# A two-slot ring of key parts, the second block's keys prepared by halves, two queues for the queries, and the query split on GpSimd

**Trace summary.** The page is one execution under the profiler, slowest core; times in us unless marked ns, Lnnn a source line. Parts: engine busy times, 40 slices in busy tenths (PEclk is TensorE's granted clock), DMA queues, the critical chain, the costliest instruction groups (busy, mean ns, idle before and its releaser), DMA issues.

```text
span 121.2 us, 3107 instructions; the slowest of 8 cores (117.7 to 121.2 us)
## 1 busy us (share of the span) xinstructions
PE 102.1 (84%) x1241; PEld 55.7 (46%) x1241; DVE 68.0 (56%) x290; ACT 73.7 (61%) x90; POOL 24.9 (21%) x29
## 2 busy tenths in 40 slices
PE   5889977695944999998998999999989998875980
PEld 1144524453522536565464465465554545331660
DVE  5959956759869426654742754212490203788560
ACT  4010463329948057989988989979879999200500
POOL 8852620013493500350000350000000000022000
PEclk9999999999997559999999999999999999999997
DMA  2889300165860007043043052052340000000001
GB/s 55 135 162 267 112 0 0 30 170 119 194 190 0 5 0 175 9 84 89 5 97 81 0 112 67 0 124 54 61 117 0 0 5 0 0 5 0 0 3 51
DMA packets 7668, 7.82 MB, mean 65 GB/s; under 512 B 1108, under 2 KB 6884, under 8 KB 7652
## 3 DMA queue, kind: packets, MB, share of 16 engines
q1 hardware_dynamic: 7124, 7.20, 24.9%
q10 hardware_dynamic: 528, 0.40, 2.0%
HBM read 2.73 MB, written 0.13 MB: 24 GB/s over the span
## 4 chain that ended last, share of the span: by engine, by line
PE 48%; ACT 19%; DVE 16%; DMA 6%; POOL 4%; issue 3%; ACTq 2%; DVEq 0%; SPq 0%
ACT probs L430 16%; PE ps L571 15%; PE ps L555 10%; DMA wmod_sb<-wmod_dram 4%; PE ps L490 4%; PE ps L449 4%; PE ps L496 3%; PE ps L483 3%; PE ps L655 2%; DMA K_op<-k_parts 2%; DVE small L759 2%; POOL small L332 2%; POOL pair_root L332 1%; DVE junk L956 1%; PE ps L661 1%
## 5 line engine op out<-in xcount | busy, mean ns | idle before, releaser
L430 ACT ACTIVATE probs<-ps 128x1024 f32<-128x1024 f32 x64 | 62.1, 1022 | 12.8 <-PE ps L555 12.4
L571 PE MATMUL ps<-probs,V_op 128*32 128x256 f32 x512 | 35.9, 400 | 1.2 <-ACT probs L430 0.4
L555 PE MATMUL ps<-Q_op,K_op 32*128 32x256 f32 x512 | 24.3, 305 | 4.8 <-ACT probs L430 3.9
L555 PEld LDWEIGHTS ps<-Q_op,K_op 32*128 32x128 f32 x512 | 18.2, 187 | 19.2 <-issue 18.6
L449 PE MATMUL ps<-ones_bf 128*128 128x512 bf16 x61 | 18.5, 448 | 2.9 <-DVE ones_bf L692 1.5
L571 PEld LDWEIGHTS ps<-probs,V_op 128*32 128x32 f32 x512 | 13.7, 112 | 14.1 <-ACT probs L430 4.3
L449 PEld LDWEIGHTS ps<-ones_bf 128*128 128x128 bf16 x61 | 6.4, 112 | 11.7 <-issue 4.5
L332 POOL TENSOR_TENSOR small<-small,half 128x4 f32<-128x4 f32 (+1 forms) x5 | 4.4, 887 | 29.3 <-DVE small L738 29.3
L363 POOL TENSOR_TENSOR tail_small<-tail_small,half 128x2 f32<-128x2 f32 x1 | 0.8, 801 | 36.1 <-DVE tail_small L984 36.1
L801 DVE COPY V_op<-ps 128x256 f32<-128x256 f32 x8 | 3.4, 420 | 8.3 <-PE ps L496 8.3
L332 POOL TENSOR_TENSOR pair_root<-pair_in,half 128x8 f32<-128x8 f32 (+1 forms) x5 | 6.9, 1385 | 4.6 <-DVE pair_in L753 4.6
(11 more groups left out here) (138 smaller groups left out, 104.3 us busy)
## 6 DMA issues: line engine op xcount, KB each, us to landing
K_op<-k_parts SPq DMA_DIRECT2D x30, 128.0 KB, 2.6
x_tm<-x_dram SPq DMA_DIRECT2D x3, 256.0 KB, 6.7
Q_op<-q_parts SPq DMA_DIRECT2D x6, 64.0 KB, 2.3
x_tm<-x_dram SPq DMA_DIRECT2D x2, 128.0 KB, 3.9
wmod_sb<-wmod_dram SPq DMA_DIRECT2D x1, 256.0 KB, 7.1
w_att_sb<-w_att_dram SPq DMA_DIRECT2D x1, 192.0 KB, 6.6
wg_f<-wgt_dram SPq DMA_DIRECT2D x1, 192.0 KB, 2.9
wu_f<-wut_dram SPq DMA_DIRECT2D x1, 192.0 KB, 3.0
```

The lines of the kernel that those rows point to most:

```text
L430: act.activation(probs[:, j % PROBS, :], score_slot(j), ACT.Exp).then_inc(S["exped"], 1)
L555: ins = pe.matmul(score_slot(2 * pair + i // 2)[:, i % 2, QT * k:QT * (k + 1)], K_op[rows, b, g, P * (t + k):P * (t + k + 1)], Q_op[rows, ...
L571: ins = pe.matmul(sums(g)[32 * i:32 * (i + 1), :], V_op[:, kt, VW * h:VW * h + 32], probs[:, (2 * pair + i // 2) % PROBS, at:at + QT], sta ...
```

**Old kernel.**

| What | us |
|---|---|
| Time, median of 3 runs | 124.12 (122.6 to 124.53) |
| The profiled execution's own time | 123.84 |
| Its span on the slowest core, core 3 | 121.2 |
| Spans of the other seven cores | 117.7 to 119.4 |
| ScalarE busy; exp (L430), 64 of them | 73.7; 62.1 |
| ScalarE idle ahead of L430, ended by scores | 12.4 |
| TensorE busy; VectorE; GpSimd | 102.1; 68.0; 24.9 |
| Scaling of two tiles by the logarithm (L767 to L771), 17.30 to 18.05 | 0.75 |
| One evacuation of transposes (L782) | 0.42 |
| Query split on VectorE (L862, L864), 22.16 to 22.90 | 0.74 |
| First score (L555) starts; the two matmuls ahead of it (L618) start | 26.63; 26.11 |

**Task.**

```python
h = _layernorm(x) * (1 + ca) + sa                    # x: (1, 2048, 128)
# log map of h at mu: sp = clip(h[1:], -8, 8); x0 = sqrt(1 + sum(sp^2) + EPS)
# d = arccosh(x0); dirv = y + xy * mu; dn = sqrt(inner(dirv, dirv))
v = d * dirv / (dn + EPS)
q, k, vv = v @ Wq.T, v @ Wk.T, v @ Wv.T              # 16 heads of 8
g_x = metric(tanh(tanh((h - mu) @ W1.T + b1) @ W2.T + b2) * 0.1)
at = softmax((q * g_x) @ k.T / sqrt(8))              # per head, over 2048 keys
out = _project_static(_project_static(mu) + (at @ vv) @ Wo.T * 0.1)
x = x + ga * out
x = x + gb * ffn(_layernorm(x) * (1 + cb) + sb)      # silu(gate) * up, hidden 384
```

**Change tried.** Five parts. (1) `k_parts` shrinks from four blocks of 512 to a ring of two slots of 256; its constant rows are set once at the start, and the two memsets of 1536 columns on GpSimd go. Before VectorE writes a slot again it waits for the loads of half n-2. (2) Halves 2 and 3 are prepared as two groups of two tiles, with logarithms taken ahead of steps 7 and 10 where there was one ahead of step 6 (j=10 is the first step of pair 5). (3) GpSimd splits the scaled queries. (4) The loads of the first keys and the queries are spread otherwise over the queues of SyncE and ScalarE; the first half's keys of group 0 go in one DMA. (5) Only the columns of `V_op` that must be one are set, and the FFN weights are loaded after the keys of half 3.

```diff
-LOG_AT = {6: 1, 20: 2, 36: 3}
+LOG_AT = {7: 2, 10: 3, 20: 4, 36: 6}
+STARTS = (0, 1, 2, 3, 4, 6)
...
-        k_parts = sb("k_parts", [P, NB, KS, BT], F32R)
+        k_parts = sb("k_parts", [P, 2, KS, QT], F32R)
...
-            return slice(2 * n, 2 * n + (2 if n < 2 else TPB))
+            return slice(2 * n, 2 * n + (2 if n < TPB else TPB))
...
+            load_k(sp, 0, 0)
+            load_k(sp, 0, 1)
             sp.wait_ge(S["q_hi"], 1)
             sp.wait_ge(S["q_low"], 1)
-            load_q(sp, 0)
+            load_q(sp, 0, 0)
             sp.wait_ge(S["shift_ready"], 1)
             sp.dma_start(plain(Q_op[ONE:P:RT, :, 0, :]), plain(shift_one)).then_inc(S["shift_in"], 16)
+            load_k(sp, 0, 2)
             for g in range(2, NG):
-                load_q(sp, g)
-                load_k(sp, 0, g)
+                load_q(sp, g, 0)
+                load_q(sp, g, 1)
+                if g == 2:
+                    load_k(sp, 0, 3)
...
-            power(RSTD_1, rstd[:, tiles(2)], vare[:, tiles(2)], mhalf[:, 0:TPB])
+            power(RSTD_C, rstd[:, tiles(2)], vare[:, tiles(2)], mhalf[:, 0:2])
+            pool.wait_ge(S["qg_ready"], 1)
+            pool.tensor_copy(q_parts[:, 0, :], qg[:, :]).then_inc(S["q_hi"], 1)
+            pool.wait_ge(S["q_hi"], 1)
+            pool.tensor_tensor(q_parts[:, 1, :], qg[:, :], plain(q_parts[:, 0, :]), ALU.subtract).then_inc(S["q_low"], 1)
             pool.memset(plain(shift_none), 0.0).then_inc(S["none_ready"], 1)
-            first_root(2, TPB)
-            pair_of_roots(2, TPB)
-            pool.memset(plain(k_parts[:, 1:NB, ONE, :]), 1.0).then_inc(S["parts_set"], 1)
-            pool.memset(plain(k_parts[:, 1:NB, ONE + 1, :]), 0.0).then_inc(S["parts_set"], 1)
+            power(RSTD_D, rstd[:, tiles(3)], vare[:, tiles(3)], mhalf[:, 0:2])
+            for n in (2, 3):
+                first_root(n, 2)
+                pair_of_roots(n, 2)
...
-            load_q(act, 1)
-            load_k(act, 0, 1)
+            load_q(act, 0, 1)
+            load_q(act, 1, 0)
+            load_q(act, 1, 1)
...
             def split_keys(n):
+                for g in range(NG):
+                    dve.wait_ge(K_loaded[n - 2][g], 16)
...
+            normal(2)
+            normalise_and_clip(2, RSTD_C)
             k_low(1, bank(4)[:, 0:QT])
             keep_values(1, bank(5)[:, 0:QT])
+            for t in numbers(tiles(3)):
+                statistics(t)
+            moments(tiles(3))
+            squares(2)
+            normal(3)
+            distance(2)
+            normalise_and_clip(3, RSTD_D)
+            to_log(2)
+            squares(3)
+            factor(2)
             dve.wait_ge(x_in[4], 16)
             for t in numbers(tiles(4)):
                 statistics(t)
-            distance(2)
+            distance(3)
             dve.wait_ge(x_in[6], 16)
             for t in numbers(tiles(6)):
                 statistics(t)
-            to_log(2)
-            factor(2)
+            to_log(3)
+            factor(3)
             moments(slice(2 * TPB, NT))
 
             for n in range(2, HALVES, 2):
                 following = n + 2 if n + 2 < HALVES else 0
                 keep_transposes(n, bank_of(TRANSPOSES, n))
```

More of the change, by code:

```diff
@@ L62 @@
         INSERT_AT[_pair] = (_what, _n)
-LOG_AT = {6: 1, 20: 2, 36: 3}
[L66 to L69, removed]
+LOG_AT = {7: 2, 10: 3, 20: 4, 36: 6}
+STARTS = (0, 1, 2, 3, 4, 6)
+(RSTD_A, RSTD_B, Y0_A, Y0_B, PAIR_A, PAIR_B, RSTD_C, RSTD_D, Y0_C, PAIR_C, Y0_D, PAIR_D,
+ RSTD_REST, Y0_E, PAIR_E, Y0_F, PAIR_F) = range(1, 18)
+Y0_OF = dict(zip(STARTS, (Y0_A, Y0_B, Y0_C, Y0_D, Y0_E, Y0_F)))
+PAIR_OF = dict(zip(STARTS, (PAIR_A, PAIR_B, PAIR_C, PAIR_D, PAIR_E, PAIR_F)))
+LOG_OF = {n: i + 1 for i, n in enumerate(STARTS)}
 def row_of(h):
@@ L211, in build @@
         gated glu_done down_ps y_ready y_stored tail epow_in epow_out flag_in flag_ps flag_ready warm
-        num_placed den_placed shift_loaded max_scores max_taken max_T shift_in parts_set first_ones none_ready unshifted""".split()
+        num_placed den_placed shift_loaded max_scores max_taken max_T shift_in first_ones none_ready unshifted""".split()
         S = {n: sem(n) for n in names}
@@ L239, in load_k, with load_q @@
             b, of = tokens(n)
[L240 to L245, removed]
+            eng.dma_start(plain(K_op[:, b, g, of]), plain(k_parts[rows_of(g), n % 2, :, :])).then_inc(K_loaded[n][g], 16)
+        def load_q(eng, g, r):
+            eng.dma_start(plain(Q_op[r:P:KS, g, :, :]), plain(q_parts[rows_of(g), :, :])).then_inc(Q_loaded[g], 16)
         block = ctx.enter_context(nc.Block())
@@ L252, in load_x @@
             def load_x(n):
-                sp.dma_start(x_tm[:, tiles(n), :], x[:, tiles(n), :]).then_inc(x_in[n], 16)
+                of = slice(2 * n, 2 * n + (2 if n < 2 else TPB))
+                sp.dma_start(x_tm[:, of, :], x[:, of, :]).then_inc(x_in[n], 16)
             load_x(0)
@@ L266, in _ @@
             sp.dma_start(wmod_sb[:, 2 * D:6 * D], wmod[:, 2 * D:6 * D]).then_inc(S["wmod_rest"], 16)
-            def load_part(n, of):
-                sp.dma_start(plain(K_op[n:P:KS, 0, 0, of]), plain(k_parts[rows_of(0), 0, n, of])).then_inc(K_loaded[0][0], 16)
-            first = slice(0, QT)
             sp.wait_ge(S["first_ones"], 2)
-            load_part(ONE, first)
-            load_part(ONE + 1, first)
             sp.wait_ge(S["Q_zero"], 1)
             sp.wait_ge(S["k_hi"], 1)
-            load_part(0, first)
             sp.wait_ge(S["k_low"], 1)
-            load_part(1, first)
+            load_k(sp, 0, 0)
+            load_k(sp, 0, 1)
             sp.wait_ge(S["q_hi"], 1)
             sp.wait_ge(S["q_low"], 1)
-            load_q(sp, 0)
+            load_q(sp, 0, 0)
             sp.wait_ge(S["shift_ready"], 1)
             sp.dma_start(plain(Q_op[ONE:P:RT, :, 0, :]), plain(shift_one)).then_inc(S["shift_in"], 16)
+            load_k(sp, 0, 2)
             for g in range(2, NG):
-                load_q(sp, g)
-                load_k(sp, 0, g)
[L289 to L296, removed]
+                load_q(sp, g, 0)
+                load_q(sp, g, 1)
+                if g == 2:
+                    load_k(sp, 0, 3)
+            for n in range(1, HALVES):
                 sp.wait_ge(S["k_hi"], n + 1)
@@ L300, in _ @@
                     load_k(sp, n, g)
+                if n == 3:
+                    for dst, src in ((wg_i, wgt), (wu_i, wut), (wd_i, wdt)):
+                        sp.dma_start(dst, src).then_inc(S["ffn_in"], 16)
             def attend(p):
@@ L324, in _ @@
             pool.memset(mhalf[:, :], -0.5).then_inc(S["const_ready"], 1)
-            pool.memset(plain(k_parts[:, 0, ONE, :]), 1.0).then_inc(S["first_ones"], 1)
-            pool.memset(plain(k_parts[:, 0, ONE + 1, :]), 0.0).then_inc(S["first_ones"], 1)
-            pool.memset(V_op[:, :, :], 1.0).then_inc(S["ones_ready"], 1)
+            pool.memset(V_op[:, :, 0:H * VW].rearrange("p t (h w) -> p t h w", h=H)[:, :, :, DH:VW], 1.0)\
+                .then_inc(S["ones_ready"], 1)
+            pool.memset(plain(k_parts[:, :, ONE, :]), 1.0).then_inc(S["first_ones"], 1)
+            pool.memset(plain(k_parts[:, :, ONE + 1, :]), 0.0).then_inc(S["first_ones"], 1)
+            pool.memset(V_op[:, :, H * VW:], 1.0).then_inc(S["ones_ready"], 1)
             pool.wait_ge(S["const_ready"], 2)
@@ L397, in k_hi @@
             def k_hi(n, of):
-                b, at = tokens(n)
                 act.wait_ge(S["k_ps"], n + 1)
-                act.activation(k_parts[:, b, 0, at], of, ACT.Identity).then_inc(S["k_hi"], 1)
+                act.activation(k_parts[:, n, 0, :], of, ACT.Identity).then_inc(S["k_hi"], 1)
             log_of(0)
@@ L413, in _ @@
             act.wait_ge(S["Q_zero"], 1)
-            act.wait_ge(S["first_ones"], 2)
-            act.wait_ge(S["k_low"], 1)
             act.wait_ge(S["q_hi"], 1)
             act.wait_ge(S["q_low"], 1)
-            act.wait_ge(S["k_hi"], 1)
-            load_q(act, 1)
-            load_k(act, 0, 1)
+            load_q(act, 0, 1)
+            load_q(act, 1, 0)
+            load_q(act, 1, 1)
             act.wait_ge(S["rest_ps"], 1)
@@ L427, in attend @@
                     if p == 0 and j in LOG_AT:
-                        log_of(2 * LOG_AT[j])
+                        log_of(LOG_AT[j])
                     act.wait_ge(S["scores"], STEPS // 2 * p + j // 2 + 1)
@@ L539, in score @@
                 if p == 0:
-                    pe.wait_ge(K_loaded[half][g], 16 * KS if half == 0 and g == 0 else 16)
+                    pe.wait_ge(K_loaded[half][g], 16)
                 if pair:
@@ L784, in k_low @@
             def k_low(n, of):
-                b, at = tokens(n)
                 dve.wait_ge(S["k_hi"], n + 1)
-                dve.tensor_tensor(k_parts[:, b, 1, at], of, plain(k_parts[:, b, 0, at]), ALU.subtract)\
+                dve.tensor_tensor(k_parts[:, n % 2, 1, :], of, plain(k_parts[:, n % 2, 0, :]), ALU.subtract)\
                     .then_inc(S["k_low"], 1)
```

(33 more changed lines are left out.)

**After the run.** Slower: a run takes 2.8% more time than it did.

The changed kernel took 127.24 us (median of 4 runs, 126.98 to 127.46) against 124.22 us for the kernel before (4 runs, 122.6 to 124.53): a ratio of 1.028, with a 95% interval of 1.015 to 1.041. It is slower, clear of the noise; that it is slower by over 2% is likely and not certain. The forecast was 123.8 us. Medians here are over all executions, ratios and intervals over those in which neither die of the chip was slowed.

The account below looks back on a forecast made before the run. It took the second block's preparation, not ScalarE's exp, to bound the attention's beginning. Of 0.3 to 0.8 us won at pair 5, half clock leaves 0.3 us net, with little else moving: 123.8 us, range 122.1 to 125.4.

Parts of the forecast that it names:

- The wait up to pair 5: Second block's preparation: two stalls become one of 4 us, score of pair 5 at 40.7 against 40.97, 0.3 to 0.8 us won.
- the first stall: Before step seven, which started at 35.05 behind the logarithm after six steps ended at 33.3; removed, ten steps run to about 37.3.
- VectorE's queue from the logarithm to the evacuated transposes: Half 2's evacuation behind all of half 3: 6.2 us from the logarithm at 34.4, to 40.6.
- The clock behind the gap: TensorE's gap from 36.8 to 40.7 should bring half clock on, maybe keep it later, giving back some of pair 5's gain.
- the net gain: At pair 5: 0.3 us left of the 0.3 to 0.8 us won, after the half clock gives some back.
- the way to the other side: Half clock, begun later, also covers pairs 6 and 7 and costs 1.5 us: 125.6 us; no chance of its own given.
- Later blocks keep their pace: Blocks after the second: no change, since the ring's waits are for loads issued some 8 us earlier.
- The start: Ahead of the attention little moves: GpSimd's split frees 0.74 us of VectorE, which then waits anyway; first score again at 26.6.

**Why the prediction was wrong.**

**The main cause.** The kernel took 127.2 us, and not some 121, because VectorE, which works in program order, evacuates the transposes of half 2 only behind all its work for half 3. TensorE then stands idle for 3.70 us in one piece ahead of the score of pair 5, and on the slowest core it runs at 1.2 GHz until the scores of pair 6 are done. With the second block prepared as one group of four tiles again, and the ring, the query split and the queues kept, the kernel took 121.1 us. With a delay on VectorE then put in front of that evacuation alone, which left TensorE idle for 3.2 us there, it took 126.5 us. Against the 124.2 us of the kernel before, this cause more than takes back what the ring saves, and makes about 1.5 of the 3.0 us that were lost; the other half lies in late starts and is open (see the start, below).

**The wait up to pair 5: right.** The forecast was that the first stall goes and the second grows, so that pair 5 gains 0.3 to 0.8 us. Measured from the first exp, pair 5 came after 14.4 us against 14.8, 0.5 us sooner. VectorE's queue from the logarithm to the evacuated transposes was put at 6.2 us and took 5.96 (36.22 to 42.18 on core 6).

**The clock behind the gap: the step that failed.** The prediction took 0.3 us as the net gain, on the ground that the lower clock would come in both kernels and that the new gap "may keep it later", which it priced at some tenths of a microsecond. The case in which it also covers the pairs behind was named as the way to the other side, at 125.6 us, which lies outside the stated range of 122.1 to 125.4. That case came, on every core: from pair 5 to pair 7 the cores took 6.2 to 6.7 us, against 4.8 to 5.9 before and 4.9 at full clock. So between these pairs the lower level cost 1.7 us (6.6 against 4.9 us in the median), where it cost 0.5 before (5.3 against 4.8 at full clock without the ring): 1.3 us lost there, where the forecast gave back 0.5 at most. The kernel before had two idle stretches of 1.8 and 1.6 us. On its slowest core the clock fell in the second, at 38.1 us, and part of its low time was over when pair 5's score started at 40.97: 3.9 us were left. In the changed kernel it fell near the end of the one long gap, on its slowest core at 41.1 us with the score at 42.33, and 5.6 us were left, all of them on work that exp waits for. On two of its cores it fell 0.9 us behind the gap and lasted 3.4 us instead of 6.8, and these too took 6.2 us from pair 5 to pair 7. The gap did not even have to be as long as this: in a kernel with the group of four and a smaller delay, one core with gaps of 1.5 and 1.3 us kept its clock and took 72.65 us from the first to the last exp; another lost it behind its gap of 1.5 us, for 6.8 us, and took 74.67.

The Trainium skill, "TensorE: Matmul & The Clock Gate", section "What's actually happening", says that the low clock is the default state and that activity releases it, and that the moment of the switch depends on where the first matmul falls against a free-running watch, so that it varies from run to run. The traces agree in that cores with the same program differ: around the gap of 3.7 us of the changed kernel the clock fell anywhere from 1.7 us before its end to 0.9 us behind it.

**A gain that was not counted, and thrown away.** The ring drops two memsets of 1536 columns on GpSimd. In the kernel before they held a `tensor_scalar` of VectorE for 2.55 us, right in the chain to pair 5. The sum of the prediction did not look for it: it built the new chain from single operations, and this one takes 0.16 us in the changed kernel. With the group of four and the ring, pair 5 came 11.5 us after the first exp against 14.8 before, and the kernel took 121.1 us. That is 3.1 us off the way from the first to the last exp (71.3 against 74.4); the halves in their order put 4.6 on it (75.9). The Trainium skill, "SBUF — State Buffer", section "Who interferes with whom", says that a `tensor_scalar` can take the port pair shared with GpSimd and that whoever issues second is blocked for the whole of the other's instruction. The trace agrees, and goes further: on all eight cores VectorE was held until the second of two memsets had ended, and not only the first. With those memsets moved to the start of the kernel before, that operation took 0.16 us and another `tensor_scalar`, 0.29 us elsewhere, took 1.3 to 2.5 us under them.

**"Later blocks keep their pace": wrong by 0.4 us.** From step 20 to step 50 the changed kernel took 34.27 us against 33.87, as did every kernel with the ring; the kernel before with only its memsets moved took 33.88. The forecast reckoned that the loads that the ring waits for have long landed, and the profile puts none of the casts' idle time down to a load. But four waits now stand in front of the cast of the keys, which starts 0.14 us after the matmul that it needs (52.90 to 53.04 for half 3 on core 6) where it started 0.03 after (50.86 to 50.89 on core 3 before), on all cores and at every half. That makes 0.1 us for each of the four halves, and the same again at half 3. That it is the waits is argued from where they stand; no run takes them out alone.

**The start: half right.** On cores that kept the full clock, the first exp came 9.23 us after the first key transposes in both kernels, so GpSimd's split moved nothing there; with the split and the queues put back the kernel took 127.5 us. But on four of eight cores the changed kernel ran at 1.2 GHz between 18 and 27 us, and the slowest core's first exp came at 29.2 us against 27.4. That is more than half of the difference between the two profiled executions. (Both of these cores had also spent 4.2 to 4.4 us on twelve early matmuls that take 2.75 on others, at a granted clock recorded as full; that delay is common to both kernels.) In the profiles the lower level between 17 us and the first exp was on none of 8 cores before, on 9 of 24 in the three kernels with the halves, and on 9 of 24 in the three with the group of four and the ring. The other executions have a mean granted clock for each core and no times. In the profiles of the changed kernel and of the one with the split and the queues put back, the cores with a mean of 0.957 or less are just those with the disturbed start; over all executions such a mean stands on 17 of 40 and on 17 of 32 cores of these two, and on 2 of 56 of the kernel before on the chip of the latter, 13 of 136 on another. (In the kernel before, a core with two low stretches of 3.4 us would escape this count.) So the disturbed start very likely came with the change, and not with the query split or the queues. The kernels that have it share the ring, whose constant rows are now set at the start, and the new setting of `V_op`; moving two memsets to the start of the kernel before brought it on all eight cores. Which part brings it here stays open: no run isolates it.

So the steps add up like this, in medians over the cores: 0.5 us won up to pair 5, 1.3 lost from there to pair 7, and 0.5 lost in the later blocks. The whole way from the first to the last exp grew by 1.5 us (75.9 against 74.4; medians of parts do not add up exactly). The other half of the 3.0 us goes with the starts (a first exp at 26.8 against 25.3 us in the median, 29.2 against 27.4 on the slowest core). The 6.1 us between this kernel and its twin with the group of four are mostly the gap's: 4.6 us of stretch, of which 2.9 lie ahead of pair 5 and 1.7 between pairs 5 and 7.

**What to carry to other kernels.**

Price a TensorE gap as its length plus the work behind it at half clock, and look where that low stretch will lie, not only whether it comes in both kernels; here gaps from 1.5 us on could bring it. When a preparation is split in parts, look where each part's consumers stand in the other engine's program order, here the evacuation that frees the bank, or the first part waits for the second and nothing is won. Moving one of them is not enough: with half 2's evacuation put ahead of half 3, pair 5 came 10.1 us after the first exp instead of 14.4, the gap came back at pair 8, and the kernel took 127.9 us. And when a change removes an operation of GpSimd, look at what VectorE did beneath it.

**What the runs showed of the hardware.**

- In the attention and ahead of it, the lower level of 1.2 GHz stood for 3.4, 6.8 or 10.2 us at a time, in all eight profiled executions. 6.8 us of it cost 2.0 us of the way from the first to the last exp when they covered pairs 5 and 6.
- It came on 24 of 24 cores around a single gap of 3.1 to 3.7 us, at pair 5 or at pair 8, and on 8 of 8 around two gaps of 1.8 and 1.6 us. Behind a gap of 1.5 to 1.6 us, before the next one began, it came on 6 of 15 cores; behind a single gap of 1.2 to 1.3 us on none of 5, behind one of 1.8 to 1.9 us on none of 3, and behind the gap of 1.2 us that every kernel has at its first exp on none of 64.
- A `tensor_scalar` of VectorE that starts while a memset of GpSimd runs was held through the next memset as well, with two of 1.38 us in a row: 2.55 us in place of 0.16 on eight of eight cores, and up to 2.46 in place of 0.29.
- A cast behind four semaphore waits whose loads had been issued long before started 0.14 us after its matmul in place of 0.03.
